# Nine unread products in TensorE's pauses at the end of the first of six stages of a decoder

### What does this kernel compute?

```python
x = x + attention_1_head(layernorm(x))      # stage 1: causal, head size 64, output projection
x = x + cross_attention_0(layernorm(x), ctx) # stage 2: 16 heads, own and context keys, gated
x = x + butterfly_ffn(layernorm(x))          # stage 3
x = x + attention_16_heads_rope(layernorm(x))
x = x + cross_attention_1(layernorm(x), ctx)
x = x + fp4_swiglu(layernorm(x))
```

```python
q = x @ wq + bq; k = x @ wk + bk; v = x @ wv + bv
w = softmax(q @ k.T / sqrt(64) + causal_mask)
z = (w @ v) @ wo + bo
```

### Which lines change?

A helper issues n matmuls of the identity's first 96 columns with 336 columns of xnT, each into one of the first two banks of PS (96 partitions). Nobody reads the results. In the last round of stage 1, two such products stand between the transposes and the weighting of the last group, two between the weighting and the output projection, and five behind the output projection. They wait for no semaphore and raise none.

```diff
@@ def p1_tensor(pe)
+            def spare(n):
+
+                for i in range(n):
+                    pe.matmul(PS[0:96, i % 2, 0:NK * T], ident[:, 0:96], xnT[:, i % 2, 0:NK * T], start=True, stop=True)
+
             inputs(0)
             pe.wait_ge(s("ld_qkv"), 16 * 5)
             pe.wait_ge(s("consts"), 5)
...
                     turned(g - 1)
                 if ours(g):
                     scores(g)
+                else:
+                    spare(2)
                 if ours(g - 1):
                     weighted(g - 1)
+                if not ours(g):
+                    spare(2)
                 if ours(g + 1):
                     inputs(g + 1)
                 if ours(g - 1):
                     if g == 1:
                         pe.wait_ge(s("ld_a"), 16 * 4)
                     output(g - 1)
+            spare(5)
```

### What does the profiler show before the change?

The page is one execution under the profiler, slowest core; times in us unless marked ns, Lnnn a source line. Parts: engine busy times, 40 slices in busy tenths (PEclk is TensorE's granted clock), DMA queues, the critical chain, the costliest instruction groups (busy, mean ns, idle before and its releaser), DMA issues.

```text
span 1222.9 us, 30858 instructions
## 1 busy us (share of the span) xinstructions
PE 1104.8 (90%) x12262; PEld 770.9 (63%) x12262; DVE 716.5 (59%) x1732; ACT 572.3 (47%) x1028; POOL 445.2 (36%) x392
## 2 busy tenths in 40 slices
PE   4979899989989999799978888879999999789997
PEld 2646777767767777566645666546666666555654
DVE  5445566656656665247625666633555555488785
ACT  2443566556646555433314544526666666412211
POOL 5579999999999920111000000001111111000000
PEclk8959999999999999899979999989999999999998
DMA  7421221222122000300000000001000000000000
GB/s 188 141 83 50 94 83 57 76 97 83 48 83 83 20 8 2 112 1 1 1 1 2 2 0 0 1 1 40 26 25 25 25 25 13 1 1 0 23 19 19
DMA packets 23740, 47.66 MB, mean 39 GB/s; under 512 B 8311, under 2 KB 15412, under 8 KB 21092
## 3 DMA queue, kind: packets, MB, share of 16 engines
q1 hardware_dynamic: 20612, 25.19, 7.0%
q0 software_dynamic: 3040, 21.17, 4.7%
HBM read 44.51 MB, written 1.84 MB: 38 GB/s over the span
## 4 chain that ended last, share of the span: by engine, by line
PE 63%; issue 16%; DVE 16%; ACT 3%; POOL 1%; DMA 1%; SPq 0%; POOLq 0%; DVEq 0%; ACTq 0%
PE PS L563 6%; PE PS L556 5%; PE PO L580 4%; PE PS L1262 4%; PE PT L594 4%; PE PO L1275 3%; PE PT L1297 3%; DVE prob L1212 3%; PE PT L1089 3%; PE PO L1316 3%; PE PT L612 2%; PE PO L1310 2%; PE PS L1533 2%; PE PO L586 2%; PE PO L1134 2%
## 5 line engine op out<-in xcount | busy, mean ns | idle before, releaser
L794 DVE TENSOR_REDUCE prob<-PS 112x2 f32<-112x224 f32 (+1 forms) x256 | 158.5, 662 | 109.9 <-PE PS L563 94.2
L717 ACT ACTIVATE big<-PS 125x896 f32<-125x896 f32 x128 | 117.6, 918 | 128.6 <-PE PS L563 128.6
L556 PE MATMUL PS<-big,qm 32*112 32x487 f32 x512 | 141.8, 629 | 24.5 <-DVE prob L794 15.2
L228 POOL TENSOR_TENSOR tick_g<-tick_g 1x1 f32<-1x1 f32 x50 | 9.2, 185 | 384.3 <-PE PO L1122 132.6
L563 PE MATMUL PS<-qm,big 32*125 32x112 f32 (+1 forms) x2048 | 141.8, 277 | 0.4 <-issue 0.4
L563 PEld LDWEIGHTS PS<-qm,big 32*125 32x125 f32 (+1 forms) x2048 | 119.1, 181 | 1.8 <-issue 1.5
L1374 ACT ACTIVATE big<-PS 125x1792 f32<-125x1792 f32 x48 | 79.6, 1658 | 32.5 <-PE PS L1262 32.5
L1468 POOL TENSOR_TENSOR qm<-qT,pmask 128x224 f32<-128x224 f32 x32 | 17.9, 559 | 204.2 <-DVE qT L1451 204.2
L556 PEld LDWEIGHTS PS<-big,qm 32*112 32x112 f32 x512 | 36.4, 174 | 65.4 <-issue 43.8
L1691 POOL TENSOR_TENSOR m_raw<-f_up,f_down 128x1024 f32<-128x1024 f32 x20 | 59.3, 3014 | 5.7 <-DVE PO L323 5.6
L1691 POOL TENSOR_TENSOR m_raw<-m_raw,f_coef 128x1024 f32<-128x1024 f32 x20 | 60.2, 3011 | 0.0
(11 more groups left out here) (293 smaller groups left out, 2573.9 us busy)
## 6 DMA issues: line engine op xcount, KB each, us to landing
ctxT<-in_ctx SPq DMA_DIRECT2D x32, 375.0 KB, 3.1
f_down<-in_L_ffn_up_weights POOLq DMA_DIRECT2D x5, 1024.0 KB, 5.3
f_coef<-in_L_ffn_up_weights POOLq DMA_DIRECT2D x5, 1024.0 KB, 6.2
f_down<-in_L_ffn_down_weights POOLq DMA_DIRECT2D x5, 1024.0 KB, 5.0
f_coef<-in_L_ffn_down_weights POOLq DMA_DIRECT2D x5, 1024.0 KB, 4.8
f_up<-in_L_ffn_W_exp SPq DMA_DIRECT2D x1, 1024.0 KB, 7.2
f_turned<-in_L_ffn_W_con SPq DMA_DIRECT2D x1, 1024.0 KB, 5.8
X<-in_x SPq DMA_DIRECT2D x2, 448.0 KB, 4.4
```

What stands on the lines that cost most here:

```text
L556: last = pe.matmul(PS[0:T, g, 0:T + TC], q[rows, m, e, :], k[rows, m, e, :], start=True, stop=True)
L717: act.activation(prob2[:, e, g:g + 2, :, :].rearrange("p r c q -> p r (c q)"), PS[0:KT, g:g + 2, 0:NB2 * T], ACT.Exp).then_inc(s("x_probs" ...
L794: last = v.tensor_reduce(nm2[:, m, e, g:g + 2, 16 * (1 - e) + part], PS[0:T, g:g + 2, lo:hi], AX.X, ALU.max, negate=True)
```

### How long did it take before?

| | |
|---|---|
| time, median of 3 runs | 1222.83 us (1222.51 to 1230.88) |
| the profiled execution, its own time | 1224.68 us |
| its span in the profile | 1222.9 us |
| TensorE (PE) busy | 1104.8 us, 90% |
| VectorE (DVE) busy | 716.5 us, 59% |
| ScalarE (ACT) busy | 572.3 us, 47% |
| GpSimd (POOL) busy | 445.2 us, 36% |
| mean granted TensorE clock | 0.962 of full |
| chain that ended last, by engine | PE 63%, issue 16%, DVE 16%, ACT 3%, POOL 1%, DMA 1% |

### What was predicted before the run?

Around the change TensorE and a short VectorE and ScalarE chain take turns; the rest of stage 2 is TensorE-bound. Savings 1.8 + 10.3 less costs 1.3 and 1.5 give 9.3 us, hence 1213.5 us, range 1209 to 1227.

### Did it help?

The edit saved 1.2% of the run time.

| | before | after |
|---|---|---|
| time, median of 5 executions each | 1227.47 us (1222.51 to 1232.19) | 1210.38 us (1207.55 to 1226.47) |
| ratio after to before, 95% interval | | 0.988 (0.9835 to 0.9925) |
| mean granted clock over the span | 0.962 (the profiled execution) | 0.975 or 0.976 in four executions, 0.964 in the one of 1226.47 us |

The kernel is faster by about 1%. It was timed in two more series: there the medians are 1212.31 us (10 executions) against 1223.17 (31), and 1208.48 us (4) against 1227.52 (13), and the ratios 0.9954 (0.9912 to 0.9995) and 0.9841 (0.9813 to 0.9868). A ratio leaves out executions that are over 1.5% above the fastest of their kernel, which in the second series cut off 10 of the 31 of the kernel before, since its fastest came at 1208.15 us. Medians here are over all executions.

What follows compares the result with a forecast made beforehand.

Steps and rivals of the forecast that it cites:

- The level: Whole kernel: the 9.3 us gain, taken off 1222.83 us for the kernel before, gives the predicted 1213.5 us.
- The clock would hold: End of stage 1 into stage 2: TensorE, busy from 60 us on almost without a break, keeps its clock.
- the other way that the prediction named: Stage seam: clock falls anyway or slightly later, nine products run at half speed, last five take 6 us; kernel 1227 us.
- The output saves 1.8 us: Last output product of stage 1, 3.75 us at the low clock against 1.98 us earlier: saves 1.8 us.
- The last five put stage 2 back by 1.3 us: Behind the last output: five products take 3.25 us in a 1.90 us pause, delaying stage 2's first transpose about 1.3 us.
- The faster products of stage 2's start save 10.3 us: Between 73 and 97 us: about 22.5 us of TensorE work, all on the path, saves 10.3 us at ratio 1.07 to 1.97.
- a new wait behind ScalarE's last norm: Start of stage 2: ScalarE's last norm keeps its length and the next evictions queue behind it, costing an estimated 1.5 us.
- The gain reaches the end: Rest of stage 2: bound by TensorE, so the 9.3 us gain was expected to reach the end.
- The chances: Whole kernel: faster by over 1% 0.18, within 1% 0.79, slower by over 1% 0.03.
- Which products matter: End of stage 1: pauses of 1.42, 1.81 and 1.90 us, with the clock falling between 65.1 and 66.9 us.

### Why was the prediction right, and where it was off?

The main cause: in the kernel before, TensorE's clock falls in the pauses at the end of stage 1 (1.42, 1.81 and 1.90 us) and stays at 1.2 GHz for 31 to 34 us, in which TensorE has all the work of stage 2's start on the path. With the nine products it stayed at 2.4 GHz there in two of three traces. From the last output product to the first weighted product of stage 2 the changed kernel took 34.5 us in place of 46.0, which is 11.5 us. With the same nine products cut from 336 to 16 columns, those 46 us come back, and with them the 1223 us of the kernel before.

The prediction was 1213.5 us, in a range of 1209 to 1227; measured were medians of 1210.38, 1212.31 and 1208.48 us. Point by point:

- **The level.** The forecast took its 9.3 us off the 1222.83 us of the first three executions of the kernel before. Over five executions its median was 1227.47 us, so the medians differ by 17.1 us in that series, nearly twice the 9.3. Over all series the means differ by 11.3 us. That the first median of the changed kernel lies only 3 us from the forecast is therefore partly luck of the starting value. The gain itself was forecast well: 9.3 us lies inside the interval of 8.2 to 14.5 us.
- **The clock would hold.** It did in two traces. The third, at 1226.47 us, had 20.4 us of low clock from 60 to 100 us in spite of the products. It fell at about 61.1 us, ahead of the first pair of products, so that the output product there already ran at half speed; it rose at about 67.9 us, at the end of the first pair, and it fell again in stage 2 at about 81.6 us, where TensorE had been busy since its pause of 0.91 us before 79.18. This second fall is much like the other way that the prediction named, a fall in the short pauses of stage 2's start with 1227 us as the time, except that the last five products ran at the full clock. Here is its timeline of PE:

```profile
61.07 3.75 PE L451 MATMUL PO<-a_wo,big 64*112 64x256 f32 x8 [0.63 <-ACT big L383]
...
72.04 3.07 PE L458 MATMUL PS<-xnT,ident 128*96 128x336 f32 x10
...
81.26 1.70 PE L566 MATMUL PS<-big,qm 32*112 32x487 f32 x4
82.88 2.87 PE L604 MATMUL PT<-ctxT,x_wa 128*128 128x375 f32 x4
```

  The products make the fall rarer and shorter, and do not exclude it. They could not prevent a fall that comes ahead of them; why it came so early in that execution, and why it came again in stage 2, was not settled.
- **The output saves 1.8 us.** The last output product took 1.98 us in place of 3.75: right.
- **The last five put stage 2 back by 1.3 us.** With them alone left out, stage 2's first transpose started 3.87 us after the output's start and not 4.81: 0.94 us. They take 3.07 us where 3.25 was estimated. Output and five together gave 0.84 us where the prediction had 0.5.
- **The faster products of stage 2's start save 10.3 us, less 1.5 us for a new wait behind ScalarE's last norm.** The wait is the term that was mis-sized. From the first transpose to the first weighted product it took 29.65 us in place of 40.36, which is 10.7 us: the 10.3 was about right, and the new wait is nil. ScalarE's evictions do follow directly on its norm, which ends at 79.26 us, but the TensorE products that need them come later in its order, and TensorE was idle before none of the products from 76 to 88 us. TensorE's waits in the rest of the start, 0.55, 0.91, 0.29, 0.80 and 0.54 us, are as long as before within 0.06 us.
- **The gain reaches the end.** In the trace of 1210.16 us stage 2's last weighted product starts 12.7 us sooner, at 486.4 us in place of 499.1; 0.8 us of it comes from an earlier start of that execution. What lies behind stage 2's first weighted product took 1104.8 to 1113.6 us in eight traces, whatever the kernel. The granted clock differs there too (from 500 to 700 us it was 0.94 in one trace of the kernel before and 0.98 in this one), but how much of the scatter comes from it was not worked out. This scatter of 9 us is nearly as large as the gain and can hide it when single executions are compared.
- **The chances.** "Within 1%" had 0.79 and "faster by over 1%" 0.18. The sum lay at 9.3 us, where the bound of 1% is 12.2 us; with the term of 1.5 us at zero and the five at 0.94 us it would have been 11.2 us, close to the bound. The first ratio, 0.988, lies just beyond the bound, with an interval that reaches to both sides, and the mean over all series, 0.9%, just within it. So the two chances should have been near each other.
- **Which products matter.** The prediction put the fall in the pause just ahead of the last output; in its trace it was there, in another of the same kernel one pause earlier. Its words set the pause of 1.90 us among those ahead of the output, but that one lies behind it, and its part in the fall was not reckoned with. The four products ahead of the output alone gave 1214.7 us, and the five behind it alone 1215.8 us, against 1212.3 us for all nine and 1223.2 us for none in the same series. Each brought a good part of the gain; that all nine bring more than either is not shown by these times, whose differences of 2 to 4 us lie within the scatter. In the trace with the first four alone, the pause of 1.90 us behind the output was enough for the clock to fall.

On the mechanism, the Trainium skill, "TensorE: Matmul & The Clock Gate", Part 1, states that "the default state is throttled, and activity releases the throttle". The traces agree in part: the clock was low after the pauses left open and rose during the last five products where these stood alone. But activity did not release it soon in the kernel before, where TensorE was busy without a pause from 79.14 us and the clock rose only at about 96.8 us. The same part also says that the number of slow products before the clock rises varies from run to run in one kernel, by the phase at the kernel's start. The granted clock of the kernel before does vary between executions, from 0.953 to 0.975; that the phase is its reason was not shown here.

### What carries over to other kernels?

Look in the windows for stretches in which TensorE is the bottleneck and its granted clock is low, and go back to the pauses ahead of them: pauses of about 5 us in all cost some 11 us here, and products that nobody reads gave that back at a price of 0.94 us. Such work belongs where TensorE waits anyway. Here nine products of 336 columns did it, and nine of 16 columns did nothing, though the profile showed TensorE nearly as busy with them; sizes in between were not tried. So go by the granted clock and not by the busy time. Where the gain comes from the clock, judge it by many executions and by the granted clock of each, for one execution of either kernel can look like the other.

### What was not expected of the hardware?

- Once low, the clock stayed low with TensorE busy all the time: from 80 to 90 us it was busy 10.00 of 10.00 us at a clock of 0.50 in all three traces that had no products of 336 columns in the pauses. With the first four products alone the clock was back by 76.66 us, in the same sequence of stage 2's products, after at most 8.5 us. What made the difference between 8 and 30 us is open. It was not tried whether the kind of product matters.
- The same kernel on one core spread from 1208.15 to 1231.16 us over 31 executions of one series, with granted clocks from 0.975 to 0.953. In another series two of 13 executions took 1427.53 and 1817.29 us, at granted clocks of 0.741 and 0.553. Neither was profiled, and what lowered the clock so far is open.
